# Turning queries and keys with transposing DMAs, in a fused two-layer kernel on one core

## The diff under test

For 15 of the 16 tiles (all but tile 0) the four turning steps of TensorE and the four copies are replaced by two DMAs that SyncE issues: `dq` turns the whole of `stq` into `qT`, `dk` the whole of `stk` into `kT`. Each raises the semaphore `ld_st` by 16. The next tile's staging, the first scores of the tile and the first load of hydra wait for it. Beside that, the listed lengths of 11 steps of hydra and the norms are altered, and the ranks of the first FFN's units; these change the order of instructions, not the instructions.

```diff
+PE_STAGED = (0,)
+NPS = len(PE_STAGED)
+
+def staged(t):
+    return [("tk0", t), ("tk1", t)] if t in PE_STAGED else [("dq", t), ("dk", t)]
...
-        A("ACT", "st_hi", t, 1950, [("qk", t), ("tk1", t - 1) if t else None], r)
+        A("ACT", "st_hi", t, 1950, [("qk", t)] + (staged(t - 1) if t else []), r)
...
+        if t not in PE_STAGED:
+            for kind, lo, free in (("dq", "q_lo", q_after(t)), ("dk", "k_lo", k_after(t))):
+                A("SP", kind, t, 4500, [(lo, t), ("score", free - 1) if free else None], r)
+            return
...
-        need = [("e" + kind, t) for kind in STAGE]
+        need = [("e" + kind, t) for kind in STAGE] if t in PE_STAGED else [("dq", t), ("dk", t)]
...
-            A("PE", "in", q, 5200, ...
+            A("PE", "in", q, 4300, ...
-            A("DVE", "yc", q, 3500, [("h_raw", q)], R5)
-            A("POOL", "taps", q, 6500, [("h_raw", q)], R5)
+            A("DVE", "yc", q, 4500, [("h_raw", q)], R5)
+            A("POOL", "taps", q, 6750, [("h_raw", q)], R5)
-            A("DVE", "series", q, 3600, [("h_e", q)], R5)
+            A("DVE", "series", q, 4750, [("h_e", q)], R5)
-            A("POOL", "yp", q, 5800, [("h_M", q)], R5)
+            A("POOL", "yp", q, 4900, [("h_M", q)], R5)
-                A("DVE", "prod1", (q, n), (1250, 2900, 1250)[n], ...
+                A("DVE", "prod1", (q, n), (3000, 2450, 1350)[n], ...
-            A("DVE", "h_yn", q, 1250, ...
+            A("DVE", "h_yn", q, 1950, ...
...
-SP_ISSUE = {"w0": 2000, ..., "x1_load": 450}
+SP_ISSUE = {"w0": 2000, ..., "x1_load": 450, "dq": 1500, "dk": 1500}
...
-FFN0_AT = [(32, 100), (107, 150), (150, 215), (200, 266), (266, 339), (437, 442), (404, 412), (412, 432)]
+FFN0_AT = [(32, 100), (107, 150), (150, 215), (193, 266), (266, 339), (407, 412), (412, 427), (404, 432)]
...
+                if kind == "dq":
+                    i = TILE[key][1]
+                    sp.wait_ge(sem("q_lo"), key + 1)
+                    if q_after(key):
+                        sp.wait_ge(sem("score"), q_after(key))
+                    sp.dma_start_transpose(out=qT[:, :, i * P:(i + 1) * P], in_=stq[:, :, :, :].rearrange("p h c d -> p (h c d)")).then_inc(sem("ld_st"), 16)
+                if kind == "dk":
+                    at = k_slot(*TILE[key]) * P
+                    sp.wait_ge(sem("k_lo"), key + 1)
+                    if k_after(key):
+                        sp.wait_ge(sem("score"), k_after(key))
+                    sp.dma_start_transpose(out=kT[:, :, at:at + P], in_=stk[:, :, :, :, :, :].rearrange("p g v e c d -> p (g v e c d)")).then_inc(sem("ld_st"), 16)
...
                 if key:
-                    act.wait_ge(sem("str"), 4 * key)
+                    wait_staged(act, key - 1)
...
                 if u == FIRST[t]:
-                    pe.wait_ge(sem("ste_act"), 2 * (t + 1))
-                    pe.wait_ge(sem("ste_dve"), 2 * (t + 1))
+                    if t in PE_STAGED:
+                        pe.wait_ge(sem("ste_act"), 2 * (t + 1))
+                        pe.wait_ge(sem("ste_dve"), 2 * (t + 1))
+                    else:
+                        pe.wait_ge(sem("ld_st"), 32 * (t + 1 - NPS))
```

More of the change, by code:

```diff
@@ L356, in hydra @@
         stored = [("x2_store", TURN[ORDER[l, s]]) for l in range(NB)]
-        A("SP", "x2a", s, 5000, stored + ([("c1_tr", (s - 1, l)) for l in range(NB)] if s else [("tk1", NT - 1)]), R0)
+        A("SP", "x2a", s, 5000, stored + ([("c1_tr", (s - 1, l)) for l in range(NB)] if s else staged(NT - 1)), R0)
         if s == 0:
@@ L378, in hydra @@
             over = [("pv", NUNIT - 1), ("out", NOG * NT - 1)] if q == 0 else []
-            A("PE", "in", q, 5200, over + [("h_u", q - 1) if q else None, ("xmid", s), ("x3l", (s - 2, 3)) if s > 1 and p == 0 else None], R5)
+            A("PE", "in", q, 4300, over + [("h_u", q - 1) if q else None, ("xmid", s), ("x3l", (s - 2, 3)) if s > 1 and p == 0 else None], R5)
             A("ACT", "h_raw", q, 1500, [("in", q)], R5)
@@ L382, in hydra @@
             A("DVE", "h_v", q, 550, [("h_raw", q), ("consts_b", 0)], R5)
-            A("DVE", "yc", q, 3500, [("h_raw", q)], R5)
-            A("POOL", "taps", q, 6500, [("h_raw", q)], R5)
+            A("DVE", "yc", q, 4500, [("h_raw", q)], R5)
+            A("POOL", "taps", q, 6750, [("h_raw", q)], R5)
             A("ACT", "h_e", q, 1600, [("h_v", q)], R5)
-            A("DVE", "conv", q, 2400, [("yc", q), ("taps", q)], R5)
+            A("DVE", "conv", q, 2600, [("yc", q), ("taps", q)], R5)
             A("ACT", "h_x", q, 2500, [("conv", q)], R5)
-            A("DVE", "series", q, 3600, [("h_e", q)], R5)
+            A("DVE", "series", q, 4750, [("h_e", q)], R5)
             A("ACT", "h_da", q, 1600, [("series", q)], R5)
@@ L394, in hydra @@
             A("DVE", "h_M", q, 450, [("mat", q), ("fc", (q, 1))], R5)
-            A("POOL", "yp", q, 5800, [("h_M", q)], R5)
+            A("POOL", "yp", q, 4900, [("h_M", q)], R5)
             for n in range(3):
-                A("DVE", "prod1", (q, n), (1250, 2900, 1250)[n], [("prod1", (q, n - 1)) if n else ("h_M", q)], R5)
+                A("DVE", "prod1", (q, n), (3000, 2450, 1350)[n], [("prod1", (q, n - 1)) if n else ("h_M", q)], R5)
             for n in range(3):
-                A("DVE", "h_y", (q, n), 1250, [("h_y", (q, n - 1)) if n else ("prod1", (q, 2)), ("yp", q), ("h_z", q)], R5)
+                A("DVE", "h_y", (q, n), 1330, [("h_y", (q, n - 1)) if n else ("prod1", (q, 2)), ("yp", q), ("h_z", q)], R5)
             A("ACT", "h_ss", q, 2300, [("h_y", (q, 2))], R5)
             A("POOL", "h_rs", q, 1300, [("h_ss", q)], R5)
-            A("DVE", "h_yn", q, 1250, [("h_rs", q), ("consts_c", 0)], R5)
+            A("DVE", "h_yn", q, 1950, [("h_rs", q), ("consts_c", 0)], R5)
             A("PE", "ytr", q, 900, [("h_yn", q)] + ([("x3_sum", (s - 1, 3)), ("x3l", (s - 1, 3))] if s and p == 0 else []), R5)
@@ L411, in hydra @@
             A("PE", "up", (s, l), 860, [("mix", s), free, ("x3_sum", (s, l - 3)) if l >= 3 else None], R0)
-            A("DVE", "x3_sum", (s, l), 1400, [("up", (s, l)), ("x3ld", s)], R0)
-            A("DVE", "bn3", (s, l), 1000, [("x3_sum", (s, l))], R0)
+            A("DVE", "x3_sum", (s, l), 1600, [("up", (s, l)), ("x3ld", s)], R0)
+            A("DVE", "bn3", (s, l), 1150, [("x3_sum", (s, l))], R0)
             A("POOL", "rstd3", (s, l), 600, [("bn3", (s, l))], R0)
@@ L449, in ffn1 @@
                 A("DVE", "ob_sum", t, 700, [e, ("norm4", t - 2) if t >= 2 else None], soon + 1, frees=("f1_down", t))
-                A("DVE", "bn4", t, 1000, [("ob_sum", t)], fill)
+                A("DVE", "bn4", t, 1150, [("ob_sum", t)], fill)
                 A("POOL", "rstd4", t, 600, [("bn4", t)], fill)
@@ L530, in place @@
                 other = self.steps[x][0] != e
-                when[x] = max(when.get(x, 0.0), end + (SLACK if other else GAP if e != "SP" else 0))
+                when[x] = max(when.get(x, 0.0), end + (SLACK + LATE_BY.get(x[0], 0) if other else GAP if e != "SP" else 0))
                 if left[x] == 0:
@@ L537 @@
 SLACK, GAP = 150, 0
-SP_ISSUE = {"w0": 2000, "w1c": 1300, "w1s": 850, "weights_a": 4500, "weights_b": 1700, "w1_load": 700, "x1_store": 450, "x1_load": 450}
+LATE_BY = {}
+SP_ISSUE = {"w0": 2000, "w1c": 1300, "w1s": 850, "weights_a": 4500, "weights_b": 1700, "w1_load": 700, "x1_store": 450, "x1_load": 450, "dq": 1500, "dk": 1500}
 START_AT = {"PE": 5100, "ACT": 6400, "DVE": 12000, "POOL": 5100, "SP": 4500}
@@ L723, in token_tile, with wait_staged @@
             return p if b % 2 == 0 else i - p
+        def wait_staged(engine, t):
+            if t in PE_STAGED:
+                engine.wait_ge(sem("str"), 4 * (t + 1))
+            else:
+                engine.wait_ge(sem("ld_st"), 32 * (t + 1 - NPS))
         def natural(t):
@@ L846, in sp_stream @@
                     if key == 0:
-                        sp.wait_ge(sem("str"), 4 * NT)
+                        wait_staged(sp, NT - 1)
                     else:
```

## The computation

```python
def _L0_attn_ref(hidden_states, Wq, Wk, Wv, Wo):      # 32 query heads, 8 key heads, head size 16
    q = (hidden_states @ Wq.T).reshape(b, s, 32, 16).transpose(0, 2, 1, 3)
    k = (hidden_states @ Wk.T).reshape(b, s, 8, 16).transpose(0, 2, 1, 3)
    v = (hidden_states @ Wv.T).reshape(b, s, 8, 16).transpose(0, 2, 1, 3)
    q, k = _rope(q, cos, sin), _rope(k, cos, sin)
    k, v = jnp.repeat(k, 4, axis=1), jnp.repeat(v, 4, axis=1)
    scores = jnp.einsum('bhsd,bhtd->bhst', q, k) / jnp.sqrt(16.0)
    attn = jax.nn.softmax(jnp.where(causal, scores, lowest), axis=-1)
    return jnp.einsum('bhst,bhtd->bhsd', attn, v).transpose(0, 2, 1, 3).reshape(b, s, 512) @ Wo.T

x = _layernorm(x + _L0_attn_ref(x, ...))   # causal attention
x = _layernorm(x + _L0_ffn_ref(x, ...))    # gated FFN, 4-bit weights, inner size 1376
x = _layernorm(x + _L1_attn_ref(x, ...))   # down to 128, two passes of a state-space mixer ("hydra"), up
x = _layernorm(x + _L1_ffn_ref(x, ...))    # gated FFN, 4-bit weights, inner size 1792
```

## Where the time went without the edit

| | before |
|---|---|
| median of 3 runs | 1513.39 us (1509.97 to 1515.15) |
| the profiled execution's own time | 1512.46 us |
| its span | 1510.7 us |
| PE busy | 1439.4 us (95%) |
| DVE busy | 1093.2 us (72%) |
| ACT busy | 821.6 us (54%) |
| POOL busy | 668.5 us (44%) |
| DMA moved | 97.13 MB, mean 64 GB/s |
| chain that ended last | PE 64%, DVE 25%, issue 4%, ACT 3%, POOL 2% |

### One profiled run, no edit

One profiled execution on the slowest core, in us unless ns is written; L12 is line 12 of the kernel. 1 busy time (PEld: TensorE's weight loads), 2 busy tenths in 40 slices (PEclk: granted clock), 3 DMA queues, 4 the chain that ended last, 5 costly groups with the idle time before them and its releaser, 6 DMA issues.

```text
span 1510.7 us, 34091 instructions
## 1 busy us (share of the span) xinstructions
PE 1439.4 (95%) x12534; PEld 1071.6 (71%) x12534; DVE 1093.2 (72%) x2401; ACT 821.6 (54%) x1768; POOL 668.5 (44%) x867
## 2 busy tenths in 40 slices
PE   7889999999999999999999899999999999999998
PEld 3556877886787678777788566676767575766875
DVE  6888887887787768888787967877696786962121
ACT  4887787776687667767676352433325241321211
POOL 5666666665665756422112444343434242521211
PEclk8799999999999999999999999999999999999999
DMA  9633334333332433200021010450001001000000
GB/s 243 161 82 84 94 94 115 92 97 109 95 85 71 109 102 84 80 2 2 34 73 33 8 36 15 171 192 29 15 1 43 15 1 43 1 15 8 8 15 14
DMA packets 92103, 97.13 MB, mean 64 GB/s; under 512 B 11482, under 2 KB 75202, under 8 KB 91042
## 3 DMA queue, kind: packets, MB, share of 16 engines
q1 hardware_dynamic: 90700, 94.88, 21.5%
q10 hardware_dynamic: 1238, 0.07, 0.1%
HBM read 75.00 MB, written 19.92 MB: 63 GB/s over the span
## 4 chain that ended last, share of the span: by engine, by line
PE 64%; DVE 25%; issue 4%; ACT 3%; POOL 2%; DMA 1%; SPq 0%; DVEq 0%; POOLq 0%; ACTq 0%
PE ps L1614 12%; PE ps L1683 9%; PE ps L1783 9%; PE ps L1629 5%; PE ps L1673 5%; PE ps L1574 4%; PE ps L1696 4%; PE ps L1803 4%; PE ps L1601 3%; DVE xraw L1388 3%; PE ps L1577 2%; PE ps L1676 2%; PE ps L1733 2%; PE ps L1592 2%; DVE yc L1346 1%
## 5 line engine op out<-in xcount | busy, mean ns | idle before, releaser
L1783 PE MATMUL ps<-x3h,w1gu 128*128 128x256 f16 x1792 | 304.6, 275 | 3.9 <-DVE prod L1458 3.5
L1218 DVE TENSOR_REDUCE nmax<-ps 128x1 f32<-128x384 f32 (+3 forms) x352 | 220.6, 635 | 78.3 <-PE ps L1676 74.8
L1083 ACT ACTIVATE pth<-ps 128x512 f16<-128x512 f32 (+1 forms) x352 | 196.0, 559 | 136.6 <-PE ps L1683 133.5
L1089 ACT ACTIVATE Pe<-ps,nmax 128x256 f32<-128x256 f32 (+3 forms) x512 | 245.8, 531 | 11.4 <-DVE nmax L1218 10.9
L1783 PE MATMUL ps<-x3l,w1gu 128*128 128x256 f16 x896 | 246.3, 275 | 0.0
L1213 DVE TENSOR_TENSOR ptl<-ps,pth 128x512 f16<-128x512 f32 (+1 forms) x352 | 217.3, 632 | 16.8 <-ACT pth L1083 15.7
L1683 PE MATMUL ps<-identf,Pe 128*128 128x128 f32 x1280 | 201.8, 277 | 0.9 <-DVE ptl L1213 0.9
L1783 PEld LDWEIGHTS ps<-x3h,w1gu 128*128 128x128 f16 x1792 | 177.2, 99 | 30.3 <-DVE prod L1458 5.1
L993 POOL TENSOR_TENSOR int1l<-prod,int1h 128x256 f16<-128x256 f32 x112 | 85.4, 767 | 184.3 <-ACT int1h L1175 184.3
L1683 PEld LDWEIGHTS ps<-identf,Pe 128*128 128x128 f32 x1280 | 140.5, 143 | 29.4 <-issue 6.9
L1673 PE MATMUL ps<-kT,qT 128*128 128x256 f16 (+3 forms) x512 | 139.0, 305 | 7.5 <-ACT Pe L1089 6.9
(11 more groups left out here) (246 smaller groups left out, 3492.9 us busy)
## 6 DMA issues: line engine op xcount, KB each, us to landing
w1gu<-w_gu SPq DMA_DIRECT2D x7, 1024.0 KB, 7.5
x_dram<-xr SPq DMA_DIRECT2D x18, 256.0 KB, 2.4
xr<-in_x SPq DMA_DIRECT2D x16, 256.0 KB, 4.3
x2a<-x_dram SPq DMA_DIRECT2D x4, 1024.0 KB, 5.2
vq<-in_q1g SPq DMA_DIRECT2D x28, 128.0 KB, 2.3
vz<-in_z1g SPq DMA_DIRECT2D x28, 128.0 KB, 3.0
vs<-in_s1g SPq DMA_DIRECT2D x28, 128.0 KB, 3.3
w_gu<-vh SPq DMA_DIRECT2D x56, 64.0 KB, 1.7
```

The costliest lines, as they stand in the source:

```text
L1083: act.activation(pth[:, u % 3, 0:g * w], ps[:, 2 + u % 2, 0:g * w], ACT.Copy).then_inc(sem("pth"), 1)
L1089: ins = act.activation(Pe[:, u % 2, x * w:(x + 1) * w], ps[:, u % 2, x * w:(x + 1) * w], ACT.Exp, bias=nmax[:, u % 4, x:x + 1])
L1218: dve.tensor_reduce(nmax[:, u % 4, 0:g], ps[:, u % 2, 0:g * w].rearrange("p (g w) -> p g w", g=g), AX, ALU.max, negate=True).then_inc(sem( ...
L1783: ins = pe.matmul(ps[:, bank, piece * H2:piece * H2 + H2], w1gu[:, j // 2, 2 * piece + pw, k, cols], px[:, k, h * H2:h * H2 + H2], start=( ...
```

## Measured

| | before | after |
|---|---|---|
| median | 1512.26 us (1509.97 to 1515.15, 4 runs) | 1487.72 us (1482.6 to 1489.93, 4 runs) |
| the profiled execution's own time | 1512.46 us | 1488.29 us |
| its span | 1510.7 us | 1486.5 us |
| PE busy / span less busy | 1439.4 / 71.3 us | 1420.9 / 65.6 us |
| mean granted clock | 0.983 | 0.972 |

What follows compares the result with a forecast made beforehand. The prediction took TensorE to bound the kernel where the change acts. From 1513 us it took 29 for the attention stage, added 2 for DMA waits and took 3 for the altered lengths: 1483 us, range 1464 to 1503.

Steps and rivals of the forecast that it cites:

- The limit: Between 300 and 400 us TensorE bounds the kernel, busy 98.6 of 100 us; relief of ScalarE and VectorE copies only helps.
- 29 us for the attention stage, nearly one for one: Attention stage: turning matmuls removed at 2.26 us per tile, 33.9 us for 15, shorten it by 29 us.
- 0 to 5 us for the altered lengths: Hydra: altered listed lengths may move its order by some us either way; 0 to 5 us gained.
- Hydra shifts forward with the end of attention: Behind attention: hydra starts once attention ends, so it moves forward with it; no separate size given.
- The DMAs hidden: Tile staging: transposing DMAs of 5 to 10 us stay hidden, except about 4 us at tile 14, partly filled.
- The way to a slower kernel: Attention: transposing DMAs take 40 us or more a pair, 15 tiles lose 4 us each, about 1540 us; chance slower 0.07.

## Looking back

### Why the prediction was right in its sum and wrong in its terms

The forecast was 1483 us, in a range of 1464 to 1503; measured were 1487.72 us, against 1512.26 before. The main cause is a pair of about equal parts. Handing the turning of queries and keys to the DMAs takes matmuls from TensorE, the engine that bounds the kernel: with the DMAs alone the kernel took 1503.6 us where the kernel before, run beside it, took 1513.3, and when TensorE turned the blocks in vain beside the DMAs it took 1506.4 us, 18.6 us over the changed kernel. The new lists order TensorE's queue better: with the new lengths and ranks and no DMA turning it took 1501.6 us. It is the lengths that count: with the DMAs, the new lengths and the old ranks it took 1489.6 us.

**The limit, right.** The forecast took TensorE as the bound and the copies of ScalarE and VectorE as no more than a help. With the turning matmuls in place and the copies gone, nothing was gained over the kernel that had both (1506.4 against 1501.6 us). The first of these also waits for both kinds of turning before it stages the next tile, which the second doesn't.

**29 us for the attention stage, nearly one for one: the step that failed.** The forecast priced the turning at 2.26 us a tile and took that off the time nearly one for one. The term was 29 us; measured were 9.7 us with the old lists and 13.8 us with the new (1501.6 to 1487.7). The last product with V ended at 814.4 us, 6.4 us earlier than before, not 29.

The price was too high. It was the time that the turning matmuls' own records cover, and the end of a burst overlaps the matmul behind it. In the kernel before (start, us, then the matmuls):

```profile
401.87 0.61 PE L1592 MATMUL ps<-identh,stk 128*128 128x128 f16 x8
402.32 0.38 PE L1673 MATMUL ps<-kT,qT 128*128 128x512 f16 x1
```

A burst of eight reads 0.61 us, but the next matmul starts 0.45 us behind its start. If each matmul of the trace is counted only for what it adds to TensorE's busy time, the 352 turning matmuls behind 200 us in the kernel with the new lists alone add 20.0 us, or 1.82 us a tile, where the view of their line says 24.7.

Window views tell where the rest went: first the whole kernel with the new lists alone, then its turning line (PE, PEld), then the changed kernel, then the first 200 us of the kernel that has the DMAs and turns the blocks on TensorE as well:

```profile
0.00:200.00 200.00, 175.20 (x1443) 119.97 (x1444) 159.50 (x317) 146.67 (x308) 122.12 (x163) 0.91 0.47 130
200.00:1511.00 1311.00, 1261.77 (x11093) 952.62 (x11091) 935.77 (x2084) 668.63 (x1455) 555.27 (x704) 0.99 0.18 54
```

```profile
0.00:50.00 50.00, 6.16 (x64) 5.38 (x64) 0.83 0.78 222
50.00:100.00 50.00, 2.16 (x32) 1.79 (x32) 0.84 0.50 130
100.00:200.00 100.00, 4.55 (x64) 3.77 (x64) 0.98 0.30 84
200.00:1511.00 1311.00, 24.71 (x352) 21.38 (x352) 0.99 0.18 54
```

```profile
0.00:200.00 200.00, 176.54 (x1320) 119.78 (x1321) 151.28 (x302) 136.47 (x297) 119.17 (x160) 0.83 0.60 149
200.00:1511.00 1311.00, 1244.38 (x10735) 930.62 (x10733) 924.70 (x2069) 651.30 (x1434) 557.87 (x708) 0.99 0.23 63
```

```profile
0.00:200.00 200.00, 172.73 (x1435) 118.99 (x1436) 157.80 (x307) 137.35 (x299) 121.05 (x160) 0.91 0.59 150
```

By 200 us the first kernel has turned five tiles and the changed one a single tile, yet both have about the same work left: 11,093 - 352 = 10,741 matmuls that don't turn, and 10,735. The saving on four tiles didn't show. Counted as above, the matmuls that don't turn, 1,283 and 1,288 of them, held TensorE for 163.7 us in the first kernel and for 172.8 us in the changed one, at a granted clock of 0.91 and of 0.83 (1.00 is full speed). Behind 200 us 20.0 us of turning fell away, the other matmuls took 2.7 us more, and idle time rose from 1299.4 - 1261.8 = 37.6 to 1286.5 - 1244.4 = 42.1 us. That leaves 20.0 - 2.7 - 4.5 = 12.8 us, which is the difference of the two profiled spans (1499.4 and 1486.5 us) but for rounding. So the forecast rightly left out tiles that are staged early, but only two, while the saving on four was lost; it priced each of the others nearly a quarter too high; and it took "no idle time" for "one for one".

The clock of the first 200 us fell for want of the turning matmuls and not for the DMAs: with the DMAs in place and the blocks turned on TensorE as well it is 0.91 again. Whether the lower clock is what cost the saving stays open. With 96 small transposes put into the gaps and the order kept, the mean clock rose from 0.972 to about 0.982 and the time stayed at 1488.9 us. A higher clock bought with more work is thus worth nothing here; a higher clock without more work wasn't tried. The Trainium skill, "TensorE: Matmul & The Clock Gate", Part 1, says that the clock is throttled by default and that activity releases it; by that rule the trace agrees, 0.64 rising to 0.72 between 50 and 100 us with the filler.

**0 to 5 us for the altered lengths: mis-sized too, the other way.** Together with the new ranks, and without the DMAs, they are worth 11.7 us; added to the DMAs with the ranks as they were, 14.0 us (1503.6 to 1489.6). The new ranks add no more than 2. The forecast read the list of lengths as noise, though it was open to comparison with the trace: the first of hydra's products on VectorE (`prod1`) took 2.97 us and was listed at 1.25, and the scaling ahead of its output transposes (`h_yn`) took up to 1.95 us and was listed at 1.25. Between 1000 and 1400 us TensorE waited for that scaling 8.4 us in four places before, 0.8 us after.

**Hydra shifts forward with the end of attention: true, and not what counts.** The first hydra projection moved by 6.4 us, from 822.1 to 815.7 us, but the last hydra output came later, 1345.8 against 1331.5 us, and the program still ended 24 us sooner: from there to the end it took 140.7 us instead of 179.2. TensorE's sum of work and idle time sets the end, not hydra's chain.

**The DMAs hidden: right.** They landed 4.8 and 4.7 us after issue, just under the 5 to 10 assumed; TensorE waited for them 1.1 us, 2 were counted. The way to a slower kernel (40 us or more a pair) did not occur.

The total was near because a term 15 to 19 us too large and one some 10 us too small offset each other. That is luck of the sum, not support for its terms.

### What to carry to other kernels

Work taken from the bounding engine pays where that engine is already full, and may pay nothing where it waits: compare what is left to do at a given time, not only busy shares. Price a burst of matmuls by the distance from its start to the next start, not by the time that its records cover (0.45 against 0.61 us here). Where an order is computed from listed lengths, compare each length with the trace first: here that was worth about as much as the large change, for no new instruction. And when every edit lays out the order anew, an experiment on part of the work may be ruled by the new order (1510 us with four tiles on TensorE); keep the order fixed when a cost of some microseconds is in dispute.

### What the runs showed of the hardware

A transposing DMA of 128 x 2,048 float16 moves in small packets. The busiest queue went from 90,700 packets and 94.88 MB to 153,100 and 110.62 MB: 2,080 packets for each of the 30 DMAs, in the trace 2,048 of 256 bytes and 32 of 4. Its share of the 16 engines' span went from 21.5% of 1510.7 us to 28.1% of 1486.5 us, which is 92.9 us more, or 3.1 us of all engines for each; an estimate from that is 169 GB/s in the moving, beside whatever other DMAs were under way, against 292 GB/s for the queue before (94.88 MB in 324.8 us). The Trainium skill, "DMA: Bandwidth & Descriptors", section "Latency and other measured facts", has 261 GB/s for a transposing DMA with a non-contiguous middle dimension; this kernel's trace shows less, and the measurement decides.

SyncE is held by each such issue longer than by a plain one: 1.96 us for the queries and 2.60 us for the keys at the median, against 0.43 us for a typical load in the same queue.

```profile
L863 SPq DMA_TRANSPOSE qT<-stq x15: 1694/1959/4014, 60.9 to 701.8; - x15
...
L869 SPq DMA_TRANSPOSE kT<-stk x15: 1791/2599/3341, 64.4 to 704.7; - x15
```
